# A three-layer interaction tower: PSUM-resident factors, nineteen split tiles in rings, and GpSimd for nine low parts of a block

## The diff under test

- Nineteen of the 40 tiles of layers 1 and 2 are split instead of twelve, single tiles spread over the groups. Their low parts are made by GpSimd for nine tiles and by VectorE for ten.
- High parts lie in a ring of two single tiles, low parts in a ring of three. VectorE makes a group's low parts after the product two groups later, and TensorE adds them two groups later.
- The factor `xk` is no longer copied to SBUF. ScalarE evacuates the outputs that go to `direct01` first, then writes the factor over both halves of the layer's own PSUM banks, from where VectorE reads it. Layer 0 of the next block starts when the last product of layer 1 has been made.
- GpSimd's gathers are placed between its low parts.
- 27 idle transposes stand ahead of the first block instead of 56. Raw weights that no longer fit are staged in `direct01`, and the last steps of the final network use other banks.

```diff
 
 P = 128
 
-SPLIT = {0: (), 1: ((4, 5), (10, 11), (14, 15)), 2: ((4, 5), (10, 11), (14, 15))}
+
+SPLIT = {0: {},
+         1: {1: "pool", 3: "dve", 5: "pool", 7: "dve", 18: "pool", 9: "dve", 11: "pool", 13: "dve", 15: "pool"},
+         2: {1: "pool", 3: "dve", 4: "dve", 5: "pool", 7: "dve", 18: "pool", 9: "dve", 10: "dve", 11: "pool", 13: "dve"}}
 P_RING, B_RING = 8, 4
+H_RING, L_RING = 2, 3
+LOW_LAG, PASS_LAG = 2, 2
 AHEAD, REST_AT = 3, 2
 LOW, MANY = 10, 21
 MID = 4
 ROUND = 1.5 * 2 ** 23
-IDLE_TURNS = 56
+IDLE_TURNS = 27
+GATHERS_FIRST = 18
 
...
         if l and t == STACK:
             return "stack"
-        return "split" if any(t in g for g in SPLIT[l]) else "whole"
+        return "split" if t in SPLIT[l] else "whole"
+
+
+    def whole(l, t):
+        return kind(l, t) == "whole"
+
+    def split(l, t):
+        return kind(l, t) == "split"
+
+    def stacked(l, t):
+        return kind(l, t) == "stack"
+
+    def cut(l, t):
+        return not whole(l, t)
+
+    def pool_low(l, t):
+        return SPLIT[l].get(t) == "pool"
+
+    def dve_low(l, t):
+        return cut(l, t) and not pool_low(l, t)
 
...
         for n, g in enumerate(groups):
             g.slot = 2 * (n + ahead) % P_RING
+        highs_before = lows_before = 0
+        if groups is prologue:
+            highs_before, lows_before = -n_tiles(prologue, split) % H_RING, -n_tiles(prologue, cut) % L_RING
+        for g in groups:
+            for k, t in enumerate(g.tiles):
+                if split(g.layer, t):
+                    g.high_slot[k] = highs_before % H_RING
+                    highs_before += 1
+                if cut(g.layer, t):
+                    g.low_slot[k] = lows_before % L_RING
+                    lows_before += 1
+        assert not n_tiles(groups[-max(LOW_LAG, PASS_LAG):], cut)
...
+                return first - n_tiles(body[len(body) + n + 1:], what) - rest
+            return first + n_tiles(self.groups[:n + 1], what) - rest
+
+        def nth_back(self, what, n, k, steps):
+
+            for m in range(n, -1 if self.prologue else -len(pairs) - 1, -1):
+                g = self.same(m)
+                for i in reversed(range(len(g.tiles) if m < n else k)):
+                    steps -= what(g.layer, g.tiles[i])
+                    if steps == 0:
+                        return m, i
...
-        high = sb("high", [P, 2, COLS], F32R)
-        low = sb("low", [P, 2, COLS], F32R)
+        high = sb("high", [P, H_RING, COLS], F32R)
+        low = sb("low", [P, L_RING, COLS], F32R)
-        stack = low[:, 0, :]
-        xk = {1: sb("xk1", [P, COLS]), 2: sb("xk2", [P, COLS])}
+        w_cut_more = direct01[:].rearrange("p (t s) -> p t s", s=S_OUT)
...
-            def gather(t, column):
-                for f in range(F):
-                    if t == 0 and f in small:
-                        continue
+            def gather(t, fields):
+                for f in fields:
                     pool.indirect_dma_start(
                         emb[:, f, :], None, tables[f],
-                        bass.IndirectOffsetOnAxis(ap=column(f), axis=0)).then_inc(s_gather, 16)
-
-            for t in range(BT):
-                if t:
-                    pool.wait_ge(s_turned, t * D // 4)
-                gather(t, lambda f: ids_sb[:, t, f:f + 1])
+                        bass.IndirectOffsetOnAxis(ap=ids_sb[:, t, f:f + 1], axis=0)).then_inc(s_gather, 16)
+
+            def lows_of(run, n):
+
+                g = run.groups[n]
+                for k, t in enumerate(g.tiles):
+                    if pool_low(g.layer, t):
+                        user = run.nth_back(cut, n, k, L_RING)
+                        if user:
+                            pool.wait_ge(s_low_pass, run.count(cut, *user))
+                        pool.wait_ge(s_high, run.count(split, n, k))
+                        pool.tensor_tensor(low[:, g.low_slot[k], :], prod[:, g.slot + k, :],
+                                           high[:, g.high_slot[k], :].bitcast(F32), ALU.subtract
+                                           ).then_inc(s_low_pool, 1)
+
+            gather(0, [f for f in range(F) if f not in small])
+            pool.wait_ge(s_turned, D // 4)
+            gather(1, range(GATHERS_FIRST))
+            first, rest = len(apart(layer(0, 0))), F - GATHERS_FIRST
+            over = len(prologue) - first
+            for n in range(len(prologue)):
+                lows_of(Run(prologue), n)
+                if n >= first:
+                    gather(1, range(GATHERS_FIRST + rest * (n - first) // over,
+                                    GATHERS_FIRST + rest * (n + 1 - first) // over))
+            first = max(TURN_AT) + 1
+            over = len(body) - first
+            for bt in range(BT - 1):
+                for n in range(len(body)):
+                    lows_of(Run(body, bt), n)
+                    if n >= first and bt + 2 < BT:
+                        if n == first:
+                            pool.wait_ge(s_turned, (bt + 2) * (D // 4))
+                        gather(bt + 2, range(F * (n - first) // over, F * (n + 1 - first) // over))
+            for n in range(len(tail)):
+                lows_of(Run(tail, BT - 1), n)
 
 
         @blk.scalar
...
-                    else:
-                        relu(xk[l + 1][maps, :], maps, c)
-                        mm = relu(xk[l + 1][rest, :], maps, c)
+                        continue
+                    if c == 0 and (not isinstance(b, int) or b):
+                        act.wait_ge(s_sum01, b)
+                    relu(direct01[rest if l == 0 else maps, :], rest, c).then_inc(s_read[l], 1)
                 if l == 2:
                     return
+
+                for c in range(CH):
+                    act.wait_ge(s_read[l], b * CH + c + 1)
+                    relu(z[l][rest, :], maps, c).then_inc(s_doubled[l], 1)
+                for c in range(CH):
+                    act.wait_ge(s_doubled[l], b * CH + c + 1)
+                    mm = relu(z[l][maps, :], maps, c)
                 mm.then_inc(s_xk[l + 1], 1)
-                if not isinstance(b, int) or b:
-                    act.wait_ge(s_sum01, b)
-                for c in range(CH):
-                    mm = relu(direct01[rest if l == 0 else maps, :], rest, c)
-                mm.then_inc(s_read[l], 1)
...
-                    if is_cut(g):
-                        act.wait_ge(s_prod, run.products(n))
-                        user = run.back(n, lambda u, k: is_cut(u) and k == len(u.tiles) - 1)
-                        if user:
-                            act.wait_ge(s_tile, run.tiles(*user))
-                        if is_split(g):
-                            rows = ROWS[l][g.tiles[0]]
-                            act.activation(high[0:rows], prod[0:rows, g.slot:g.slot + 2, :], ACT.Copy
+                    for k, t in enumerate(g.tiles):
+                        if split(l, t):
+                            act.wait_ge(s_prod, run.products(n))
+                            user = run.nth_back(split, n, k, H_RING)
+                            if user:
+                                u = run.same(user[0])
+                                act.wait_ge(s_high_pass, run.count(split, *user))
+                                if pool_low(u.layer, u.tiles[user[1]]):
+                                    act.wait_ge(s_low_pool, run.count(pool_low, *user))
+                                else:
+                                    act.wait_ge(s_low_dve, run.count(dve_low, *user))
+                            act.activation(high[:, g.high_slot[k], :], prod[:, g.slot + k, :], ACT.Copy
                                            ).then_inc(s_high, 1)
-                        else:
-                            act.activation(stack[0:MAPS, :], prod[0:MAPS, g.slot + 1, :], ACT.Copy
-                                           ).then_inc(s_high, 1)
...
             def low_part(run, n):
 
                 g = run.same(n)
-                rows = ROWS[g.layer][g.tiles[0]]
-                dve.wait_ge(s_high, run.cuts(n))
-                if is_split(g):
-
-                    dve.tensor_tensor(low[0:rows], prod[0:rows, g.slot:g.slot + 2, :],
-                                      high[0:rows].bitcast(F32), ALU.subtract).then_inc(s_low, 1)
-                else:
-                    dve.tensor_tensor(stack[MAPS:P, :], prod[0:MAPS, g.slot + 1, :],
-                                      stack[0:MAPS, :].bitcast(F32), ALU.subtract).then_inc(s_low, 1)
+                for k, t in enumerate(g.tiles):
+                    if not dve_low(g.layer, t):
+                        continue
+                    dst = low[:, g.low_slot[k], :]
+                    if split(g.layer, t):
+                        user = run.nth_back(cut, n, k, L_RING)
+                        if user:
+                            dve.wait_ge(s_low_pass, run.count(cut, *user))
+                        dve.wait_ge(s_high, run.count(split, n, k))
```

(150 more changed lines are left out.)

18 lines of the change are left out of this document (12 added, 6 removed).

## The computation

```python
for idx, (W, b) in enumerate(params):          # W: (39, 39 or 64, 128)
    z = jnp.einsum('bhd,bkd,hks->bsd', x0, xk, W) + b[None, :, None]
    z = jax.nn.relu(z)
    if idx != n_layers - 1:
        half = z.shape[1] // 2
        xk = z[:, :half, :]
        direct.append(z[:, half:, :])
    else:
        direct.append(z)
logit = jnp.sum(jnp.concatenate(direct, axis=1), axis=-1)
...
h = jnp.concatenate([logit, dense_ctx], axis=1)
h = jnp.maximum(h @ W_top1 + b_top1, 0.0)
h = jnp.maximum(h @ W_top2 + b_top2, 0.0)
y = h @ W_top3
```

## The kernel as it stood

| what | value |
|---|---|
| time, median of three runs (lowest to highest) | 704.98 us (703.99 to 706.94) |
| profiled execution: its own time, and its span | 706.57 us, 704.8 us |
| TensorE matmul busy | 675.2 us, 96% of the span |
| VectorE busy | 596.2 us, 85% |
| ScalarE busy | 205.9 us, 29% |
| GpSimd busy | 218.5 us, 31% |
| chain that ended last | TensorE 81%, DMA 11%, VectorE 3% |
| mean granted TensorE clock | 0.985 |

### One profiled run, no edit

The page is one execution under the profiler, slowest core; times in us unless marked ns, Lnnn a source line. Parts: engine busy times, 40 slices in busy tenths (PEclk is TensorE's granted clock), DMA queues, the critical chain, the costliest instruction groups (busy, mean ns, idle before and its releaser), DMA issues.

```text
span 704.8 us, 6635 instructions
## 1 busy us (share of the span) xinstructions
PE 675.2 (96%) x2012; PEld 363.2 (52%) x2012; DVE 596.2 (85%) x351; ACT 205.9 (29%) x230; POOL 218.5 (31%) x143
## 2 busy tenths in 40 slices
PE   6788989999999999999999999999999999899997
PEld 5743444555455545555455545555555545354455
DVE  7667759998899889989999989988999997987581
ACT  1133133322242224222432225313322243123221
POOL 6378860068888100088688000000000000000000
PEclk9898999999999999999999999999999999999999
DMA  7699967996599539974799449962998269900000
GB/s 206 174 229 231 237 207 168 233 220 173 138 230 234 177 98 236 234 216 133 156 232 234 148 132 234 236 195 82 226 233 257 76 161 234 237 17 1 0 0 2
DMA packets 50501, 120.99 MB, mean 172 GB/s; under 512 B 11346, under 2 KB 22956, under 8 KB 50373
## 3 DMA queue, kind: packets, MB, share of 16 engines
q1 hardware_dynamic: 42951, 115.88, 66.0%
q10 hardware_dynamic: 3212, 3.77, 1.7%
q0 software_dynamic: 4320, 1.11, 1.6%
HBM read 118.17 MB, written 4.91 MB: 175 GB/s over the span
## 4 chain that ended last, share of the span: by engine, by line
PE 81%; DMA 11%; SPq 3%; DVE 3%; issue 1%; ACT 0%; DVEq 0%; ACTq 0%
PE banks L999 75%; DMA x0b<-x_dram 6%; DMA x0rep<-in_tbl_dram 2%; DMA x_dram<-turned 2%; DVE prod L896 2%; DMA x0rep<-x_dram 2%; PE banks L1086 1%; PE banks L951 1%; SPq L462 1%; PE banks L1080 1%; SPq L409 1%; PE banks L1079 1%; PE banks L956 1%; DVE low L852 1%; SPq L455 0%
## 5 line engine op out<-in xcount | busy, mean ns | idle before, releaser
L999 PE MATMUL banks<-prod,w_whole 128*128 128x512 f32 (+1 forms) x1056 | 472.3, 599 | 6.5 <-DVE prod L896 6.5
L896 DVE TENSOR_TENSOR prod<-x0rep,xk 128x2048 f32<-128x2048 f32 (+1 forms) x161 | 360.1, 2274 | 30.8 <-ACT xk L659 14.6
L999 PEld LDWEIGHTS banks<-prod,w_whole 128*128 128x128 f32 (+1 forms) x1056 | 201.4, 192 | 235.1 <-issue 225.7
L557 POOL DMA_INDIRECT emb<-in_tbl_dram,ids_sb x135 | 217.6, 1612 | 168.1 <-PE banks L956 114.0
L695 ACT ACTIVATE high<-prod 128x2048 fp32r<-128x2048 f32 x48 | 91.7, 1910 | 220.0 <-DVE prod L896 134.3
L852 DVE TENSOR_TENSOR low<-prod,high 128x2048 fp32r<-128x2048 f32 x48 | 109.9, 2289 | 29.1 <-ACT high L695 29.0
L999 PE MATMUL banks<-high,w_high 128*128 128x512 f32 x192 | 76.9, 481 | 0.0
L659 ACT ACTIVATE xk<-banks,bias 64x512 f32<-64x512 f32 x64 | 43.7, 683 | 91.5 <-PE banks L999 91.0
L896 DVE TENSOR_TENSOR prod<-x0b,x0a 117x2048 f32<-117x2048 f32 (+1 forms) x28 | 56.6, 2022 | 9.5 <-DMA x0b<-x_dram 9.5
L999 PE MATMUL banks<-high,w_low 128*128 128x512 f32 x192 | 59.6, 392 | 0.0
L999 PE MATMUL banks<-low,w_high 128*128 128x512 f32 x192 | 52.2, 394 | 7.2 <-DVE low L852 7.2
(11 more groups left out here) (78 smaller groups left out, 185.8 us busy)
## 6 DMA issues: line engine op xcount, KB each, us to landing
x0rep<-x_dram SPq DMA_DIRECT2D x312, 256.0 KB, 9.6
x0b<-x_dram SPq DMA_DIRECT2D x49, 468.0 KB
x0a<-x_dram SPq DMA_DIRECT2D x7, 468.0 KB
emb<-in_tbl_dram,ids_sb POOLq DMA_INDIRECT x135
x_dram<-turned SPq DMA_DIRECT2D x12, 156.0 KB
w_whole<-in_L_rec_w_dram SPq DMA_DIRECT2D x4, 256.0 KB, 3.3
x0rep<-in_L_rec_w_dram SPq DMA_DIRECT2D x6, 128.0 KB, 3.4
w_cols<-in_L_rec_w_dram ACTq DMA_DIRECT2D x1, 760.5 KB
```

Source lines behind the costliest of these rows:

```text
L557: pool.indirect_dma_start(emb[:, f, :], None, tables[f], bass.IndirectOffsetOnAxis(ap=column(f), axis=0)).then_inc(s_gather, 16)
L896: dve.tensor_tensor(dst, in0, in1, ALU.mult).then_inc(s_prod, 1)
L999: mm = pe.matmul(z[l][:, cols], weights, data[:, cols], start=start, stop=stop)
```

## On the chip

The kernel now needs 13.1% more time.

The changed kernel takes 798.92 us (median of four runs, 791.43 to 801.71) against 705.2 us before: a ratio of 1.131, 95% interval 1.127 to 1.135. It is slower by 94 us. The profiled execution took 801.71 us with a span of 799.9 us.

The account below looks back on a forecast made before the run. TensorE, busy for 96% of the span, was taken to bound the kernel, with VectorE close behind. Terms: 705 - 20 + 48 - 5 = 728 us, put at 724 as stalls may be partly hidden; range 695 to 742.

Parts of the forecast that it names:

- TensorE's saving: Matmuls of all eight blocks: seven more split tiles in each relieve TensorE by 2.5 us a block, 20 us in all.
- the high slots in layer 2: Layer 2: a split tile's high waits until the low of the second split tile before it is made; 48 us in all.
- the ring: Two high slots in layer 2: tile 7 waits for product (18, 19), tile 11 for (12, 13), then a low and a high.
- the factor of layer 2 comes later: Start of layer 2: factor ready five evacuations of 0.69 us after the second bank instead of two, 2 us later.
- its products cost the same from PSUM: VectorE's products: same cost with the factor in PSUM; five with one PSUM operand average 1.64 us.
- the price of the stalls in layer 2: Layer 2: TensorE stalls about 7 us a block, 5 us where transposes fill gaps, 8 x 6 = 48 us.
- 0.23 us for one of a split tile: TensorE's passes: those of a split tile follow at 0.23 us, six take 1.36 us, against 1.72 us for a whole f32 tile.
- each high about 1.06 us: ScalarE in layer 2: a waiting high needs about 1.06 us once the low of 1.22 us is made.
- every low part of VectorE at 1.22 us: VectorE: a low part of one tile takes 1.22 us.
- the start, forecast 5 us shorter: Before the first block: 29 fewer idle transposes, and low parts that are waited for later, save about 5 us.

## Looking back

### Why the prediction was right in its direction and wrong in its size

**The main cause.** A split tile reaches TensorE in two parts: a high part that ScalarE writes into a slot, and a low part that VectorE or GpSimd makes from it. The changed kernel loses 94 us because these parts come late in layer 2, and TensorE pays for it twice: over the span it stands idle 66.6 us more, and its matmuls take 28.5 us longer for less work, as the granted clock in the stage of layer 2 fell from 1.00 to 0.84. The parts are late for three reasons. There are only two high slots, each held until a late low part is made: with four slots alone the kernel took 744.6 us instead of 798.9. ScalarE evacuates layer 0 of the next block ahead of one of the highs: with that moved behind the last high alone it took 768.3 us. These two gains do not add up: together they gave 749.9 us. And GpSimd's nine subtractions a block end late and hold up VectorE, the engine that makes the other low parts and all products: with both of these changes, and subtractions over an eighth of the columns, it took 714.2 us. Without GpSimd's low parts and with ten split tiles far apart, the rest of the change took 710.6 us.

**Right: TensorE's saving would be lost to the high slots in layer 2.** The forecast followed the ring: tile 7 waits until the low of tile 4 is made, tile 11 until that of tile 9. The trace shows stalls before these highs, 1.99 and 2.15 us in one block, each released by a high that waited for a low part of VectorE. The whole loss of a steady block lies in the stage of layer 2, 54.2 us against 41.8.

**Right: the factor of layer 2 comes later, and its products cost the same from PSUM.** The first product started 1.48 us after the second bank's evacuation began before (335.61 to 337.09 us) and 3.21 us after (464.25 to 467.46), 1.7 us later against 2 us forecast. A pair product takes 2.28 us either way.

**Wrong: the price of the stalls in layer 2, forecast at 7 and 5 us a block, 48 us in all, against 20 us saved on matmuls.** The idle time was near that size, 7.4 us in one block, but partly by luck: in the next block only 1.99 + 2.15 us stand before tiles 7 and 11, and 3.23 us before tile 18, for a reason that the forecast did not have. The step that failed is the gain of 20 us: it became 28.5 us of longer matmuls, because the sum priced TensorE's passes as if the clock stayed at its upper level. The forecast also left out two of the three things that make the parts late.

- *The clock.* The sum took every pass at its time at the upper level, 0.23 us for one of a split tile. In the stage of layer 2 the granted clock fell to 0.84, that is, TensorE ran part of it at the lower of its two levels, 1.2 GHz, after stalls of 2 to 3.2 us had followed one another; before the change it was 1.00 there, at 2.4 GHz, and no stall showed. TensorE was busy 46.8 us instead of 41.8. Four more split tiles should have saved it 4 x 0.36 = 1.4 us there, so the lower level cost about 6.4 us in this block, an estimate from these figures. That is nearly as much as the stalls, and with them it makes up the 12.4 us that the stage grew: 7.4 + 6.4 - 1.4. The Trainium skill, "TensorE: Matmul & The Clock Gate", section "HAM oscillation — how this bites in real kernels", describes a loop of matmuls that pays for the clock again each time it waits. This trace agrees in that, with 0.84 in the stage with stalls and 1.00 in the stage without; the page's loop waits for a DMA, TensorE here for high parts.
- *ScalarE's order.* The forecast gave each high about 1.06 us and did not ask what else stands in ScalarE's queue. The evacuation of layer 0, 3.7 us, stands between the highs of tiles 7 and 18. It makes a stall of 3.23 us; and VectorE waited 44.7 us over the span for ScalarE's copy of the stacked tile, 15.9 us with the evacuation moved. Moved behind the last high it won 31 us by itself, nothing beside four slots, and 12 us beside four slots and short subtractions.
- *GpSimd.* The forecast priced every low part of VectorE at 1.22 us and gave GpSimd's subtractions no term at all. VectorE's ten low parts took 1.38 us on average, not 1.22, the stacked one 1.68; with four slots they took 1.60 us. The Trainium skill, "SBUF — State Buffer", section "Who interferes with whom", says that a VectorE instruction with two SBUF inputs contends with a GpSimd instruction that reads SBUF, and one with at most one SBUF input does not. The traces agree: with both inputs in SBUF 2.73 us beside a subtraction and 1.21 us without one, with one input in PSUM 2.27 us either way.

**Wrong: the start, forecast 5 us shorter.** Layer 1 of the first block ended at 106.3 us instead of 98.7, 7.6 us later. The idle transposes did shrink, from 7.64 to 4.07 us. But TensorE was held up afterwards. The waits between 25 and 66 us after (engine, line, what it waited for; us in total, times, longest):

```profile
PE banks L1103 <- DVE prod L999: 11.3, 3, 5.7
...
ACT w_high L726 <- DMA direct<-in_L_rec_w_dram: 6.9, 1, 6.9
...
DVE w_low L910 <- ACT w_stack L729: 4.3, 1, 4.3
```

ScalarE waits 6.9 us for raw weights that are now staged in `direct01` before it can cut them, VectorE waits for ScalarE with the next products behind it, and TensorE waits for the products. That this wait costs the 7.6 us is not shown: with ten split tiles ScalarE waited even longer for its raw weights, 8.2 us, and the first layer 1 ended at 99.3 us, with the same 27 idle transposes. All runs with nineteen split tiles ended it at 104.6 to 108.9 us. So the forecast's saving of 5 us had left out what nineteen split tiles, nine of them with GpSimd, add to the start; through which wait they add it stays open.

**What stays open.** Making the low parts one product earlier gave 795.9 us, within the spread of the changed kernel, so the slots' hold is not set by that lag alone. Why the late evacuation wins nothing beside four slots as long as GpSimd subtracts in full was not tested. In one block the stall before tile 18 was gone, and TensorE waited 1.75 us for a low part of GpSimd instead. The trace shows VectorE busy for about 91% of the loop there, but it was 92% before the change as well. With nineteen split tiles no run came below the kernel before, so the 20 us that TensorE should save were not seen in any time: in the best of them, 714.2 us, the start was 6.8 us longer, and TensorE was busy for 97.8% of the time from 200 to 600 us, 100% before.

### What to carry to other kernels

When work moves from the busiest engine to a chain of others, follow one buffer slot round the whole chain (who fills it, who frees it, and what stands ahead of each in its engine's queue), and count the clock that falls after the stalls as well as the stalls. Before GpSimd takes elementwise work from VectorE, look at how many of VectorE's own instructions near it read two operands from SBUF: those were held up here, while those with one operand in PSUM were not. A ring's depth is to be chosen with the number of items in flight: two slots that held up no high at ten split tiles far apart cost tens of microseconds at nineteen.

### What the hardware showed that was not expected

- A subtraction of 128 x 1024 takes GpSimd 2.38 us and VectorE 1.22 us; when both run at once, the one that started later is lengthened by about the time shared (1.52 us for 1.64). GpSimd is held up as well: in the run with low parts one product earlier, a subtraction that began 0.2 us after a low part of VectorE took 3.25 us.
- A gather issued by GpSimd did not lengthen a low part of VectorE beside it (1.21 us).
- With stalls of 2 to 3.2 us, three in some 20 us, the granted clock of a 54 us stage averaged 0.84 to 0.91. In the run with ten split tiles and none of GpSimd's low parts, where TensorE was busy for 99.6% or more of the time from 200 to 600 us, it was 1.00.
